# A graph transformer of five layers: ScalarE writes the mask into PSUM ahead of the score products

## What was changed

For heads 1 to 7 of layer 1 and for layers 2 and 3, the identity product that writes the mask is gone. ScalarE copies the mask from SBUF into the PSUM bank instead (the new steps `lay` and `relay`), once the bank's former contents have been read, and the score products add to it. Head 0 and layers 0 and 4 keep the identity product. In `transposed_product` only the first product of the bank has the start flag and only the last the stop flag. The semaphore for the finished mask is shared by the two slots of a seat. All tables of steps are new; of them only ScalarE's table for the loop is shown.

```diff
@@ -17,6 +17,7 @@
 EPS = 1e-5
 LO = 32
 FIRST = 1
+LAID = (2, 3)
 
 F32 = mybir.dt.float32
 F32R = mybir.dt.float32r
@@ -74,146 +75,149 @@
 
...
     "ACT": steps_of("""
-y0 turn 0, y1 turn 0, o0 probs 1, y0 project 0, y0 values 0, y1 project 0, y0 score 0, o0 turn 2, y1 values 0
-y0 probs 0, o0 project 2, o1 turn 2, y1 score 0, y1 probs 0, o0 values 2, o0 score 2, o1 project 2, y0 turn 1
-o0 probs 2, o1 values 2, y1 turn 1, o1 score 2, y0 project 1, y1 project 1, o1 probs 2, y0 values 1, o0 turn 3
-y1 values 1, y0 head_exp 0, o0 project 3, y1 head_exp 0, o0 values 3, y0 head_exp 1, o0 score 3, o1 turn 3
-y1 head_exp 1, o0 probs 3, o1 project 3, y0 head_exp 2, y1 head_exp 2, o1 score 3, o1 values 3, y1 head_exp 3
-o1 probs 3, y0 head_exp 3, o0 turn 4, y1 head_exp 4, y0 head_exp 4, o0 project 4, y1 head_exp 5, o0 values 4
-y0 head_exp 5, o1 turn 4, y1 head_exp 6, o0 score 4, y0 head_exp 6, o1 project 4, y1 head_exp 7, o0 probs 4
-y0 head_exp 7, o1 values 4, o1 score 4, o1 probs 4, y1 probs 1
+y1 turn 0, y0 turn 0, y0 project 0, y0 values 0, o1 probs 1, y1 project 0, y0 score 0, y0 probs 0, o0 turn 2
+y1 score 0, y1 values 0, o0 project 2, y1 probs 0, o0 relay 2, o1 turn 2, o0 values 2, o0 score 2, o1 project 2
+o0 probs 2, o1 relay 2, y0 turn 1, o1 values 2, y1 turn 1, o1 score 2, y0 project 1, o1 probs 2, y1 project 1
+y0 values 1, o0 turn 3, y0 head_exp 0, o0 project 3, y0 lay 0, y1 values 1, o0 relay 3, y1 head_exp 0
+o0 values 3, y1 lay 0, y0 head_exp 1, o1 turn 3, y0 lay 1, o0 score 3, y1 head_exp 1, o0 probs 3, y1 lay 1
+o1 project 3, y0 head_exp 2, o1 relay 3, y0 lay 2, y1 head_exp 2, o1 values 3, y1 lay 2, o1 score 3
+y0 head_exp 3, o1 probs 3, y0 lay 3, y1 head_exp 3, o0 turn 4, y1 lay 3, y0 head_exp 4, y0 lay 4, y1 head_exp 4
+o0 project 4, y1 lay 4, y0 head_exp 5, o0 values 4, y0 lay 5, o1 turn 4, y1 head_exp 5, y0 head_exp 6, y1 lay 5
+y0 lay 6, o1 project 4, o0 score 4, y0 head_exp 7, o0 probs 4, y1 head_exp 6, o1 values 4, o1 score 4, y1 lay 6
+o1 probs 4, y1 head_exp 7, y0 probs 1
 """),
...
@@ -358,7 +362,8 @@
         pt_made, attended = sems("pt_made"), sems("attended")
         g_product, g_hi_made, g_made = sems("g_product"), sems("g_hi_made"), sems("g_made")
         v_product, v_made, pt_lo_made = sems("v_product"), sems("v_made"), sems("pt_lo_made")
-        mask_made = sems("mask_made")
+        mask_made = seat_sems("mask_made")
+        laid = sems("laid")
         scored, max_found, exp_made = sems("scored"), sems("max_found"), sems("exp_made")
         inv_made = sems("inv_made")
         summed = sems("summed")
@@ -376,6 +381,7 @@
         head_exp, head_lo, flip_asked = seat_sems("head_exp"), seat_sems("head_lo"), sem("flip_asked")
         flipped = [[sem(f"flipped{j}_{k}") for k in range(2)] for j in range(PAIR)] * 2
         head_done, head_read = seat_sems("head_done"), seat_sems("head_read")
+        mask_laid = seat_sems("mask_laid")
         heads_normed = seat_sems("heads_normed")
 
         block = ctx.enter_context(nc.Block())
@@ -515,10 +521,10 @@
 
             pe.wait_ge(ident_made, 3)
 
-            def three(dst, l_hi, l_lo, r_hi, r_lo, first, last):
-                pe.matmul(dst, l_hi, r_hi, start=first, stop=False)
-                pe.matmul(dst, l_hi, r_lo, start=False, stop=False)
-                return pe.matmul(dst, l_lo, r_hi, start=False, stop=last)
+            def three(dst, l_hi, l_lo, r_hi, r_lo, first, last, over=False):
+                pe.matmul(dst, l_hi, r_hi, start=first, stop=False, skip_group_check=over)
+                pe.matmul(dst, l_hi, r_lo, start=False, stop=False, skip_group_check=over)
+                return pe.matmul(dst, l_lo, r_hi, start=False, stop=last, skip_group_check=over)
 
             def transposed_product(s, b, weight):
 
@@ -526,8 +532,10 @@
                 for c in range(C):
                     for d in range(C):
                         k = slice(c * P, (c + 1) * P)
+
+
                         mm = three(dst[:, c, :], h[:, d, k], w[:, d, k], xt_hi[s][:, d, :], xt_lo[s][:, d, :],
-                                   d == 0, d == C - 1)
+                                   c == 0 and d == 0, c == C - 1 and d == C - 1)
                 return mm
 
             def product(s, b, weight, added=None):
@@ -582,18 +590,23 @@
 
             def score(s, i, l):
                 dst = two(s, 1)
-                pe.wait_ge(g_made[s], i * len(ONE_HEAD) + ONE_HEAD.index(l) + 1)
-                if l == 0:
-                    pe.wait_ge(mask_made[s], i + 1)
-                pe.matmul(bank[s][1][:, :], identb[:, :], mask[s][:, :, :].rearrange("p c n -> p (c n)"), start=True, stop=False)
+                over = l in LAID
+                if over:
+                    pe.wait_ge(laid[s], i * len(LAID) + LAID.index(l) + 1)
+                else:
+                    pe.wait_ge(g_made[s], i * len(ONE_HEAD) + ONE_HEAD.index(l) + 1)
+                    if l == 0:
+                        pe.wait_ge(mask_made[s], use(s, i) + 1)
+                    pe.matmul(bank[s][1][:, :], identb[:, :], mask[s][:, :, :].rearrange("p c n -> p (c n)"), start=True, stop=False)
                 for c in range(C):
                     k = slice(c * P, (c + 1) * P)
                     if l in (0, 4):
                         for e in range(C):
                             mm = three(dst[:, c, :], g_hi[s][:, e, k], g_lo[s][:, e, k], xt_hi[s][:, e, :],
-                                       xt_lo[s][:, e, :], False, c == C - 1 and e == C - 1)
+                                       xt_lo[s][:, e, :], False, c == C - 1 and e == C - 1, over)
                     else:
-                        mm = pe.matmul(dst[:, c, :], qk[s][:, 0, k], qk[s][:, 1, :], start=False, stop=(c == C - 1))
+                        mm = pe.matmul(dst[:, c, :], qk[s][:, 0, k], qk[s][:, 1, :], start=False, stop=(c == C - 1),
+                                       skip_group_check=over)
                 mm.then_inc(scored[s], 1)
 
             def probs(s, i, l):
@@ -631,12 +644,14 @@
                 u, dst, q = use(s, i), two(s, 0), r // 2
                 if r % 2 == 0:
                     pe.wait_ge(stacked[s][q % 2], u * 128 + 64 * (q // 2) + 64)
-                if r >= 1:
-                    pe.wait_ge(head_exp[s], u * HEADS + r)
-                pe.matmul(bank[s][0][:, :], identb[:, :], mask[s][:, :, :].rearrange("p c n -> p (c n)"), start=True, stop=False)
+                if r == 0:
+                    pe.matmul(bank[s][0][:, :], identb[:, :], mask[s][:, :, :].rearrange("p c n -> p (c n)"), start=True, stop=False)
+                else:
+
+                    pe.wait_ge(mask_laid[s], u * (HEADS - 1) + r)
                 for c in range(C):
                     mm = pe.matmul(dst[:, c, :], stack[s][:, q % 2, 0, r % 2, c * P:(c + 1) * P],
-                                   stack[s][:, q % 2, 1, r % 2, :], start=False, stop=(c == C - 1))
+                                   stack[s][:, q % 2, 1, r % 2, :], start=False, stop=(c == C - 1), skip_group_check=(r > 0))
                 mm.then_inc(head_scored[s], 1)
 
             def head_output(s, i, r):
@@ -713,6 +728,15 @@
                 dst = heads_t if l == 1 else pt_hi
                 act.activation(dst[s][:, :, :], two(s, 0), ACT.Copy).then_inc(pt_made[s], 1)
 
+            def relay(s, i, l):
+
+                if l not in LAID:
+                    return
+                act.wait_ge(g_made[s], i * len(ONE_HEAD) + ONE_HEAD.index(l) + 1)
+                if l == 0:
+                    act.wait_ge(mask_made[s], use(s, i) + 1)
+                act.activation(two(s, 1), mask[s][:, :, :], ACT.Copy).then_inc(laid[s], 1)
+
             def head_exp_of(s, i, r):
                 u = use(s, i)
                 act.wait_ge(head_maxed[s], u * HEADS + r + 1)
@@ -727,10 +751,15 @@
                     a = act.activation(p32[s][r % 2][:, c, :], two(s, 0)[:, c, :], ACT.Exp, bias=head_max[s][:, r, c:c + 1])
                 a.then_inc(head_exp[s], 1)
 
+            def lay_mask(s, i, r):
+
+                act.wait_ge(head_exp[s], use(s, i) * HEADS + r + 1)
+                act.activation(two(s, 0), mask[s][:, :, :], ACT.Copy).then_inc(mask_laid[s], 1)
+
             for s in range(SLOTS):
                 act.sem_inc(pt_made[s], FIRST)
-            all_turns(act, turns, {"turn": turn, "project": project, "values": values, "score": score, "probs": probs,
-                                   "head_exp": head_exp_of},
+            all_turns(act, turns, {"turn": turn, "project": project, "values": values, "score": score, "probs": probs, "relay": relay,
+                                   "head_exp": head_exp_of, "lay": lay_mask},
                       FIRST_ORDERS["ACT"], ORDERS["ACT"], LAST_ORDERS["ACT"])
 
 
@@ -850,7 +879,7 @@
                 dve.wait_ge(scored[s], FIRST + i * len(ONE_HEAD))
                 dve.tensor_scalar(mask[s][:, :, :], adj_sb[s][:, :, :], 0.0, -BIG, ALU.is_equal,
```

(120 more changed lines are left out.)

38 lines of the change are left out of this document (15 added, 23 removed).

## What the kernel has to compute

```python
# layers 0 and 4; layers 2 and 3 are alike, with narrow Q, K and x itself in the place of V
Q, K, V = x @ Wq, x @ Wk, x @ Wv
sc = jnp.einsum('bld,bmd->blm', Q, K) * scale
sc = jnp.where(adj == 0, -jnp.inf, sc)          # layers 2 and 3: -1e10, and attn = 0 where masked
w = jax.nn.softmax(sc, axis=-1)
x = layer_norm(x + jnp.einsum('blm,bmd->bld', w, V) @ Wo + bo, gamma, beta)
# layer 1: the same with 8 heads of width 32
scores = jnp.einsum('bnhd,bmhd->bhnm', q, k) * scale
attn = jax.nn.softmax(jnp.where((adj == 0)[:, None], -jnp.inf, scores), axis=-1)
h = jnp.einsum('bhnm,bmhd->bnhd', attn, v).reshape(b, n, d) @ Wo + bo
```

## The kernel as it stood

| | |
|---|---|
| median of three runs | 1541.18 us |
| the profiled execution | 1546.02 us, span 1544.2 us |
| TensorE (PE) busy | 1376.2 us, 89% of the span |
| VectorE (DVE) busy | 1269.9 us, 82% |
| ScalarE (ACT) busy | 918.0 us, 59% |
| GpSimd (POOL) busy | 970.3 us, 63% |
| chain that ended last, by engine | PE 53%; SP's queue 17%; ACT 8%; DMA 7%; issue 6%; POOL 5% |

### Its profile

The page is one execution under the profiler, slowest core; times in us unless marked ns, Lnnn a source line. Parts: engine busy times, 40 slices in busy tenths (PEclk is TensorE's granted clock), DMA queues, the critical chain, the costliest instruction groups (busy, mean ns, idle before and its releaser), DMA issues.

```text
span 1544.2 us, 34341 instructions
## 1 busy us (share of the span) xinstructions
PE 1376.2 (89%) x11488; PEld 1282.9 (83%) x11488; DVE 1269.9 (82%) x3283; ACT 918.0 (59%) x2369; POOL 970.3 (63%) x935
## 2 busy tenths in 40 slices
...
GB/s 133 190 105 85 163 51 183 44 132 123 76 174 34 161 86 120 129 52 191 47 155 87 93 161 42 191 44 139 116 89 165 30 181 66 145 109 81 146 15 14
DMA packets 339868, 167.74 MB, mean 109 GB/s; under 512 B 280672, under 2 KB 311008, under 8 KB 339680
## 3 DMA queue, kind: packets, MB, share of 16 engines
...
...
## 4 chain that ended last, share of the span: by engine, by line
PE 53%; SPq 17%; ACT 8%; DMA 7%; issue 6%; POOL 5%; DVE 4%; POOLq 0%; ACTq 0%; DVEq 0%
PE bank L519 12%; PE bank L520 12%; PE bank L521 12%; SPq L435 9%; SPq L443 7%; DMA p_t<-p 4%; PE bank L555 3%; PE bank L624 3%; ACT p L725 3%; DMA stack<-parts 3%; PE bank L610 3%; PE bank L596 2%; ACT xt L727 2%; POOL xres L1022 2%; PE bank L636 1%
## 5 line engine op out<-in xcount | busy, mean ns | idle before, releaser
L1065 POOL TENSOR_TENSOR rstd<-var_eps,half 128x2 f32<-128x2 f32 x160 | 113.7, 710 | 277.4 <-DVE var_eps L943 270.1
L725 ACT ACTIVATE p<-bank,head_max 128x256 f16<-128x256 f32 x512 | 220.5, 497 | 91.0 <-DVE head_max L956 74.7
L1022 POOL TENSOR_TENSOR xres<-y,row_g 128x512 f32<-128x512 f32 x160 | 206.3, 1289 | 42.5 <-DVE y L949 38.1
L1059 POOL TENSOR_TENSOR p<-xt,p 128x512 f16<-128x512 f32 x128 | 148.7, 1163 | 112.9 <-ACT xt L727 73.9
L1024 POOL TENSOR_TENSOR xres<-xres,row_b 128x512 f32<-128x512 f32 x160 | 207.6, 1298 | 12.5
L956 DVE TENSOR_REDUCE head_max<-bank 128x2 f32<-128x512 f32 x256 | 175.6, 687 | 47.0 <-PE bank L638 45.3
L1059 POOL TENSOR_TENSOR p<-prob,p 128x512 f16<-128x512 f32 x128 | 148.5, 1166 | 75.0 <-PE bank L654 66.4
L949 DVE TENSOR_SCALAR y<-bank,mean_var,rstd 128x256 f32<-128x256 f32 x320 | 157.1, 538 | 7.3 <-POOL rstd L1065 7.3
L519 PE MATMUL bank<-v,xt_hi 128*128 128x256 f32 x512 | 153.0, 299 | 8.4 <-DVE xt_lo L900 8.1
L519 PE MATMUL bank<-xt_hi,wh_qk 128*128 128x256 f32 x512 | 153.8, 300 | 6.4 <-DVE xt_lo L844 6.3
L707 ACT ACTIVATE prob<-bank,neg_max 128x256 f32<-128x256 f32 x256 | 120.3, 482 | 65.0 <-DVE neg_max L886 64.9
(11 more groups left out here) (164 smaller groups left out, 4945.7 us busy)
## 6 DMA issues: line engine op xcount, KB each, us to landing
stack<-parts SPq DMA_DIRECT2D x512, 128.0 KB, 2.5
...
p_t<-p SPq DMA_TRANSPOSE x256, 3.3
...
```

Of the source, the lines that this page charges most:

```text
L725: act.activation(p16[s][:, r % 2, c, 0, :], two(s, 0)[:, c, :], ACT.Exp, bias=head_max[s][:, r, c:c + 1])
L1022: pool.tensor_tensor(xres[s][:, :, :], y[s][:, :, :], wide(f"g{l - 1}"), ALU.mult).then_inc(scaled[s], 1)
L1059: pool.tensor_tensor(p16[s][:, r % 2, :, 1, :], p32[s][r % 2][:, :, :], p16[s][:, r % 2, :, 0, :], ALU.subtract).then_inc(head_lo[s], 1)
```

## Expected

TensorE was taken to set most of the end. Removing 288 mask products saves 66 us, a third to a half of it lost, leaving about 39 us: 1541 - 39 = 1502 us, range 1468 to 1534.

## Timing with the edit

Run time went up by 2.5%.

| | median | ratio to before | 95% interval |
|---|---|---|---|
| before | 1541.33 us | | |
| after | 1579.95 us (1578.03 to 1584.93) | 1.0251 | 1.0220 to 1.0283 |

The account below looks back on a forecast made before the run.

Parts of the forecast that it names:

- nearly worth its own length: Mid-run TensorE: work it issues counts almost fully while no other engine becomes slowest; 288 mask products off saves 66 us.
- the 39 us left after the discount: Whole kernel: a third to a half of the 66 us saving is lost to longer head chains, ScalarE crowding and waits.
- 0.23 us for each product: TensorE's chain: a mask product takes 0.23 us before the score product follows; 288 x 0.23 = 66 us.
- still behind TensorE and VectorE on average: ScalarE over a turn of four graphs: gains 22 us, ends near 142 of some 184 us, not the slowest.
- The size of a copy: ScalarE's 288 mask copies of 128x512: 616 ns each, adding 177 us, or 22 us a turn.
- The longer chain of a head, 0.39 us each: Rival, head steps: ScalarE's strict order holds back the rest; 112 us added against 66 saved, about 1587 us; slower, chance 0.10.
- The new orders only place the work; I give them no term of their own.: All engines' new tables of steps: they only place the work and got no term in the forecast.

## Review

### Why the prediction was wrong

**The main cause.** The change moved work from an engine whose relief was worth nothing to one that had no room where the work landed. With the new tables of steps and the products left out, 288 copies on ScalarE whose result no other engine waited for raised the time from 1559.32 us (ratio to before 1.010, interval 1.0074 to 1.0126) to 1581.72 us (1.0265, 1.0228 to 1.0302), about 22 us by the medians. That is the time of the changed kernel, 1579.95 us. A further part is the new tables alone, with all mask products still on TensorE and no copies: 1552.96 us, 1.007 (1.0045 to 1.0095), about 11 us. The 6 us between these two parts, from the new tables with the products to the same tables without them, are not clear of noise, as the intervals overlap; leaving the products out gained nothing against either.

**What TensorE issues is "nearly worth its own length".** This is the step that failed first: the prediction valued each product taken off TensorE at nearly its full length, because TensorE was busy 174.7 of 190 us. With the 288 mask products left out of the kernel before, and nothing in their place, the time was 1544.24 us (1.0012, 0.9987 to 1.0038): by the interval the relief is worth at most 2 us (0.13%), not 66 us and not the 39 us left after the discount. TensorE's busy time fell by 36.4 us and its idle time rose by 35.2 us. Of the 288 products 224 are in the heads, where the trace before already had windows of 10 us with TensorE at 8.2 and 9.0 of 10 us beside DMA engines at a mean share of 0.94 to 1.05 and ScalarE at 7.6 to 8.6. Which of these sets the pace of the head stretch once TensorE is relieved was not isolated; TensorE's waits for the transposing DMA grew most, from 16.3 to 26.7 us in 760 us, and the share of SP's queue and the DMA in the chain of waits rose from 24% to 29%.

**0.23 us for each product.** Too high on average as well. With the 288 products left out TensorE's busy time fell by 36.4 us, 0.13 us each. From one start to the next without idle between, mask product and the two score products took 0.46 us in most cases before; the score products alone took mostly 0.23 to 0.43 us after, according to what stands around them, so that 0.23 us for the mask product is the difference at its largest. And a relieved TensorE ran slower: the mean granted clock was 0.967 before, 0.956 with the products left out and 0.949 in the changed kernel. In these traces the clock fell from its upper level, 2.4 GHz, to the lower, 1.2 GHz, after gaps. One case: in the changed kernel TensorE stood idle for 2.89 us up to 658.75 us, and the granted clock was 0.51 in the 6 us from 659 us on:

```profile
659.00:665.00 6.00, 4.72 (x25) 4.11 (x24) 1.80 (x5) 1.68 (x3) 2.92 (x3) 0.51 0.16 51
```

The Trainium skill, page "TensorE: Matmul & The Clock Gate", Part 1, says that the gate follows how busy the array has been recently; the trace agrees. So part of what is taken off TensorE comes back as slower products: in the run with the mask products left out, the product of `xt_hi` and `wh_qk` took 311 ns on average, against 300 ns before.

**ScalarE "still behind TensorE and VectorE on average".** The order was right (ScalarE was busy 132 to 133 of 190 us, VectorE 155 to 158 and TensorE 168 to 170) and decided nothing; the 142 of some 184 us forecast for ScalarE were somewhat too many. In the head stretch ScalarE went from 24.6 to 29.9 of 30 us. The Trainium skill, page "Perfetto Trace Analysis", section "Optimization Strategy", says that a kernel may have regimes with different most-contended engines; the windows of this trace show two, one with TensorE at 10.00 of 10 us and one with ScalarE at 9.93 to 10.00 of 10 us.

**The size of a copy.** The prediction added 288 x 0.616 = 177 us to ScalarE, with the duration of copies of the same shape. ScalarE's busy time rose by 133 us, 0.46 us each. In the profile a head's copy has 702 ns between 480 and 1240 us, more than 616, but a duration is not the time that a copy takes from the engine: behind each other ScalarE's instructions overlap, and the next one started 0.52 us after a copy (median). The term was a third too large, and that is not what turned the sign: cheaper copies than forecast still made the kernel slower.

**The longer chain of a head, 0.39 us each.** This was the prediction's rival: each head's scores come later by the copy's extra length, 112 us in all against 66 us saved, which gives 1587 us. That is near the measured time, by luck, since the sum is wrong. The relief is nothing, and the delay for the scores costs nothing either: with the copies written to a place that no other engine waits for, the time did not fall (1581.72 us). What was right in that sentence is the strict order, in which a copy holds back ScalarE's exponentials and evictions.

**"The new orders only place the work; I give them no term of their own."** Wrong by 11 us in themselves. With the copies they do help: in the old tables, with each copy right behind the step that frees its bank, the kernel took 73 us more than before (1614.99 us; 1.0487, 1.0446 to 1.0527) and ScalarE stood for 29% of the chain of waits; in the new ones it took 39 us more, and ScalarE stood for 12%.
